# The copy of v to four partition groups as four transfers of 32 rows

## The diff under test

The one transfer read the batch's 32 rows through a source with an outermost dimension of four and stride zero, and wrote 128 partitions. Now four transfers each read the same 32 rows and write 32 partitions. All four signal the same semaphore, so GpSimd's wait counts 64 for a batch in place of 16. The bytes written to SBUF are the same.

```diff
                     w.wait_ge(d_s0, 32)
-                    src = vs_rows[q, bb % QB].unsqueeze(0).to_broadcast([4, H, S * L])
-                    sp.dma_start(VB[:, 2 + s].rearrange("p s j n -> p (s j n)"), src).then_inc(d_vb[s], 16)
+
+                    for c in range(4):
+                        sp.dma_start(VB[H * c:H * c + H, 2 + s].rearrange("p s j n -> p (s j n)"),
+                                     vs_rows[q, bb % QB]).then_inc(d_vb[s], 16)
                     yield
...
-                    w.wait_ge(d_vb[s], 16 * (bb // 2 + 1))
+                    w.wait_ge(d_vb[s], 64 * (bb // 2 + 1))
```

## The computation

```python
r, k, v, w = ...          # each (b, l, H, S), from projections of x
def step(s, rkvw):
    r_t, k_t, v_t, w_t = rkvw
    a = k_t[..., :, None] * v_t[..., None, :]
    out = jnp.einsum('bhi,bhij->bhj', r_t, u * a + s)
    s = a + w_t[..., :, None] * s
    return (s, out)
_, out = jax.lax.scan(step, s0, rkvw)
...
x1 = x + og * g @ Wo.T    # og: out, normalized by head
```

## Where the time went without the edit

| | |
|---|---|
| median of 3 runs | 1031.74 us (1027.22 to 1032.15) |
| profiled execution, its own time | 1036.34 us |
| span of the profiled execution | 1034.6 us |
| granted TensorE clock, mean | 0.927 |
| TensorE busy | 894.3 us (86%) |
| VectorE busy | 682.1 us (66%) |
| ScalarE busy | 394.1 us (38%) |
| GpSimd busy | 493.4 us (48%) |
| moved by DMA | 100.38 MB, mean 97 GB/s |

### Profiler output for the unedited kernel

One profiled execution on the slowest core, in us unless ns is written; L12 is line 12 of the kernel. 1 busy time (PEld: TensorE's weight loads), 2 busy tenths in 40 slices (PEclk: granted clock), 3 DMA queues, 4 the chain that ended last, 5 costly groups with the idle time before them and its releaser, 6 DMA issues.

```text
span 1034.6 us, 11160 instructions
## 1 busy us (share of the span) xinstructions
PE 894.3 (86%) x3980; PEld 383.5 (37%) x3980; DVE 682.1 (66%) x875; ACT 394.1 (38%) x807; POOL 493.4 (48%) x403
## 2 busy tenths in 40 slices
PE   3789798989699896897799689997689998999998
PEld 1334233433234232332333243433234443444444
DVE  5256488889599685866878888757786435541451
ACT  2124123422224213130433363435263453744685
POOL 1001675668468744766489686748461102110110
PEclk8799898999799987988899799997889998999999
DMA  7173449323654537661552103251402031010001
GB/s 265 32 171 98 147 126 194 111 90 109 135 174 151 155 69 172 154 189 37 168 146 63 36 26 107 85 114 48 126 1 81 5 97 43 29 41 0 21 21 41
DMA packets 92985, 100.38 MB, mean 97 GB/s; under 512 B 21890, under 2 KB 63106, under 8 KB 90882
## 3 DMA queue, kind: packets, MB, share of 16 engines
q1 hardware_dynamic: 86018, 87.08, 31.6%
q10 hardware_dynamic: 6912, 12.59, 3.4%
HBM read 65.05 MB, written 33.55 MB: 95 GB/s over the span
## 4 chain that ended last, share of the span: by engine, by line
PE 49%; DMA 21%; DVE 9%; POOL 7%; ACT 5%; issue 5%; SPq 3%; ACTq 0%; DVEq 0%; POOLq 0%
PE PS L1348 31%; DMA VB<-scr_vs 10%; PE PS L1477 4%; DMA scr_v<-STG 4%; PE PS L1357 3%; PE PS L1592 3%; DMA LS<-scr_o 3%; DMA scr_o<-OT 2%; POOL VB L736 2%; PE PS L1415 2%; POOL VB L744 2%; PE PS L1569 2%; POOL VB L740 2%; DVE M L1065 2%; DVE VB L1170 1%
## 5 line engine op out<-in xcount | busy, mean ns | idle before, releaser
L1348 PE MATMUL PS<-M,W 128*128 128x512 f32 x544 | 266.9, 633 | 17.1 <-DVE M L1065 12.0
L736 POOL TENSOR_TENSOR VB<-KR,VB 128x1008 f32<-128x1008 f32 x64 | 129.7, 2026 | 175.2 <-PE PS L1477 123.7
L1170 DVE TENSOR_TENSOR_SCAN VB<-PS,VB 128x512 f32<-128x512 f32 x128 | 149.2, 1207 | 65.6 <-POOL VB L744 60.2
L1348 PEld LDWEIGHTS PS<-M,W 128*128 128x128 f32 x544 | 103.4, 200 | 164.0 <-issue 141.9
L744 POOL TENSOR_TENSOR VB<-VB 128x1008 f32<-128x1008 f32 x64 | 150.7, 2355 | 4.6
L1062 DVE TENSOR_TENSOR VB<-VB,PS 128x2048 f32<-128x2048 f32 x64 | 146.0, 2282 | 1.8
L626 POOL TENSOR_SCALAR NM<-MV 128x2 f32<-128x2 f32 (+1 forms) x24 | 5.7, 239 | 277.8 <-DVE MV L1305 177.2
L740 POOL TENSOR_TENSOR VB<-WG,VB 128x1008 f32<-128x1008 f32 x64 | 127.8, 1996 | 0.0
L1348 PE MATMUL PS<-W,M 128*128 128x512 f32 x224 | 107.4, 615 | 4.8 <-DVE M L1065 4.8
L1477 PE MATMUL PS<-VB,HEAD 128*32 128x512 f32 x512 | 76.3, 671 | 19.0 <-DVE VB L1062 13.6
L1323 DVE TENSOR_REDUCE SM<-PS 128x1 f32<-128x512 f32 x64 | 43.7, 687 | 71.7 <-PE PS L1592 70.9
(11 more groups left out here) (189 smaller groups left out, 1231.9 us busy)
## 6 DMA issues: line engine op xcount, KB each, us to landing
VB<-scr_vs SPq DMA_DIRECT2D x16, 1024.0 KB
W<-in_w SPq DMA_DIRECT2D x8, 1024.0 KB, 9.3
scr_vs<-STG SPq DMA_DIRECT2D x64, 64.0 KB, 4.5
scr_v<-STG SPq DMA_DIRECT2D x16, 256.0 KB, 6.4
scr_w<-STG ACTq DMA_DIRECT2D x16, 256.0 KB, 7.1
scr_k<-STG ACTq DMA_DIRECT2D x16, 256.0 KB, 3.0
KR<-scr_k SPq DMA_DIRECT2D x16, 256.0 KB, 3.6
WG<-scr_w SPq DMA_DIRECT2D x16, 256.0 KB, 4.8
```

Source lines behind the costliest of these rows:

```text
L736: po.tensor_tensor(vo, KO[:, 0:N2 - 1].unsqueeze(1).to_broadcast([P, S, N2 - 1]), VB[:, 2 + s, 0, :, 1:N2], ALU.mult).then_inc(g_kv, 1)
L1170: sc = dv.tensor_tensor_scan(s_, PS[:, 5, :], b_, 0.0, ALU.mult, ALU.add)
L1348: mm = pe.matmul(o, l, r, start=i == 0, stop=i == 3)
```

## On the chip

Faster: a run takes 6.3% less time than it did.

The changed kernel took 966.06 us, median of 4 runs (965.57 to 967.54), against 1031.95 us (1027.22 to 1035.31) of the kernel before on the same chip: a ratio of 0.937 with a 95% interval of 0.933 to 0.941, 66 us less.

What follows compares the result with a forecast made beforehand. TensorE, busy for 86% of the span in fixed order, was taken to set the pace. Two thirds of 28.7 us of its waits, 19 us, came off 1031.7 us, giving 1013 us, range 988 to 1029.

Steps and rivals of the forecast that it cites:

- the last term of the sum: TensorE's waits: of 28.7 us idle for scan's products, scr_o and STG, two thirds, 19 us, taken as gain.
- The discount: TensorE's waits: only two thirds of 28.7 us counted, as stores' small packets and fixed order would keep some.
- The three waits named: TensorE idle 13.6 us for the scan's products, 6.2 for the load of scr_o, 8.9 for ScalarE's STG.
- Left-out waits: TensorE's other waits of this kind, called smaller and given no size of their own.
- The reach of the slow copy: Same four DMA engines: loads of scr_r and scr_o and stores from STG queue behind the copy and should gain.
- The copy's own time: Copy of v: four transfers should use all sixteen engines, the megabyte taking 8 to 10 us, some 10 less.
- The price on SyncE's queue: SyncE: three more issues of 0.58 us, 1.7 us a batch, 28 us over the run, mostly in idle time.
- The other side: Small transfers don't spread, extra issues delay stores and loads, 7 or 8 us reach TensorE: 1039 us; slower: chance 0.07.

## Afterwards

### Why the direction was right and the size wrong

**The main cause.** The old copy of v had a leading dimension of four, and its packets ran on four of the sixteen DMA engines: 3.5 in flight in the mean, 16.5 us for a megabyte (the median of 16 copies), where the changed kernel has 11.5 in flight and takes 6.3 us. While it ran, GpSimd waited for v (51.5 us in total, 4.2 in the changed kernel), and what was issued behind it landed late: the load of scr_r after 18.0 us, against 7.4. Reordering the old single transfer so that the 32 heads stand outermost, and nothing else, took the kernel to 969.3 us, against 1032.0 before and 966.1 with the change (this form puts the rows of v on other partitions, so it shows the time and isn't a kernel to use). A single transfer with eight outermost took 976.3 us, with 7.0 in flight. The row of the trace, a plateau of 2/10 of DMA share through the old copy, agrees with the rule of the Trainium skill, "DMA: Bandwidth & Descriptors", section "Rules for kernel authors", that an outermost dimension of size c below 16, such as a broadcast with a stride of zero, confines the whole transfer to at most c engines.

**The step that failed** is the last term of the sum, what reaches TensorE. Of three of its waits, 28.7 us together, two thirds were taken as gain, 19 us, and the time was put at 1013 us; TensorE's busy time, 894.3 us, was left as it was. The measured gain is 66 us, or 68.8 between the two profiled spans: 45.8 us less idle time of TensorE and 23.0 us less busy. Four things were wrong in the term:

- The discount. The three waits named (for the scan's products, for the load of scr_o, for ScalarE's STG) fell from 13.6, 6.2 and 8.9 us to 2.0, 0.4 and 0.6. So 25.7 of the 28.7 us went, not two thirds. One wait for STG grew, from 3.7 to 9.8 us, but other small ones fell by more.
- Left-out waits. A second wait for STG, 8.2 us in the matmuls of L1415, was passed over among the smaller ones. It fell to 0.4 us. The slots of STG are freed by stores; I laid these waits partly on the stores' own small packets. But when the changed kernel got an extra, unawaited transfer on four engines behind each copy, both STG waits were back at 8.1 and 7.4 us, so it was the queueing. The rest of the 45.8 us, 12.3, is the balance of many waits that I didn't list.
- The clock. The sum took TensorE's busy time as fixed. It fell from 894.3 to 871.3 us with the same 3980 matmuls, 23.0 us, as the mean granted clock rose from 0.927 to 0.966. By stages, 6.3, 26.2, 13.3 and 0 us less idle time came with a clock that rose from 0.90 to 0.93, 0.91 to 0.97, 0.93 to 0.97 and 0.99 to 1.00. The clock has two levels, 1.2 and 2.4 GHz, and the stage with the most idle time removed is the one whose clock rose most; a wait that goes would then be worth more than its own length. This fits the Trainium skill, "TensorE: Matmul & The Clock Gate", section "What's actually happening", which says that the gate is set by how busy the array has been recently. That less idle time causes the higher clock is read from the traces, not tested alone.
- The reach of the slow copy. The sum gave 15.1 us to what queues behind the copy (the waits for scr_o and STG) and 13.6 to the scan's products. The queueing reached further: with v early but four engines occupied by an extra transfer that nobody awaits, the kernel took 1007.5 us, so 41 of the 66 us were back, and of the wait for the scan's products 7.8 us were there too. The load of scr_r landed after 14.6 us. The 41 us are a size and no bound: the extra adds 16.8 MB of writes to HBM, but holds its engines for 11.1 us where the old copy held them for 16.5. When GpSimd waited for the extra too, the kernel took 1020.7 us, some 13 us more, on another chip.

**The copy's own time** was right: 8 to 10 us were expected from issue to landing, and the first copy took 8.7 us from its first issue to GpSimd's start on it, where the old one took 19.8. Each quarter of a copy lands 7.2 us after its issue (median).

**The price on SyncE's queue** was rightly taken as nothing, though 28 us were expected of issuing: the issues of the copy take 35.2 us in place of 11.1, 24 us more, and SyncE's share of the chain that ended last is 3% in both kernels. The kernel with one transfer and the heads outermost, which saves these issues, took 969.3 us and was no faster than the changed one.

**A second part, half explained.** The number of engines alone isn't the whole gain. Four transfers that each stay on four engines took 985.0 and 982.7 us in two forms, with 8 KB packets of 0.34 and 0.35 us, where the old copy, on as many engines, had 0.47 and the kernel took 1032 us. So the forms with quicker packets on the same number of engines take 47 to 49 us less than the old one, and the other engines bring the remaining 17 to 19. Either measure alone brings most of the gain, since the two overlap: one transfer on 16 engines, 969.3 us. The forecast knew nothing of this part. Had the small transfers stayed on four engines, most of the gain would have come even so, for a reason that the forecast didn't have; in that respect its direction was also lucky.

Why the old copy's packets are slow stays open, and the runs narrow it. That one row is read by four engines at once is excluded: with other rows for each engine they took 0.46 us and the kernel 1032.4. That it is one long transfer isn't enough: the extra transfer, also a single one of 128 rows with four outermost, had packets of about 0.32 us, but it wrote to HBM. So the writes to SBUF are under suspicion. Writes 32 partitions apart by the four engines were quick in one form (0.35 us), but there the copy was split in four and each engine stepped by four partitions from row to row, where the old copy stepped by one. A single transfer on four engines that writes SBUF in another order of partitions was not run.

**The other side**, that the small transfers don't spread and SyncE's extra issues end it at 1039 us, didn't come: even the forms in which the four transfers don't spread were 47 us faster than before, not slower.

### What to carry to other kernels

Look at the outermost dimension of every transfer: where the DMA share sits flat at a fraction such as 2/10 while a large transfer runs, that transfer may be confined to a few engines. Reordering its dimensions takes no more issues, but it can move the rows to other partitions, as it did here; then several transfers with a large outermost dimension do the same at the price of their issues, 24 us of SyncE's queue here and none of the kernel's time. Count its price in the transfers that are issued behind it, of all tensors, and not only in the wait for its own data; here that was the larger part, 41 us against some 13. And where TensorE sets the pace below its full clock, expect that a removed wait gives back some of its busy time too: here 23.0 us beside 45.8 us of idle time, half as much again.

### What the runs showed of the hardware

- For the same 8 KB packets on four engines, one transfer of 1 MB into SBUF has 0.47 us each, four transfers of 256 KB have 0.34 and 0.35 us in two forms, and one transfer of 1 MB from HBM to HBM has about 0.32 us; cause open.
- A transfer on four engines delays transfers of other tensors issued behind it: 256 KB of scr_r landed after 18.0 us behind the old copy and after 7.4 us behind the changed one, the 1 MB load of scr_o after 27.9 and 11.9 us.
- Sixteen engines that write into 32 partitions at a time, as each of the changed kernel's transfers does, have packets of 0.57 us; spread over 128 partitions with the heads outermost they have 0.36 us, and the copy takes 4.5 us in place of 6.3. One transfer with eight outermost, on eight engines over 128 partitions, has 0.56 us, so the number of partitions can't be the whole reason; it wasn't tested, and the kernel gains nothing from it.
